# Four attention layers on one core: slot 0's text norm by a Gram matrix, slot 6's full softmax in the tail of layer 0, and a new order of the early transfers

## The edit

- Slot 0's text in SBUF is no longer loaded. A new hop G in the filling multiplies the context by itself into the 256 by 256 Gram matrix of the keys (upper block triangle, off-diagonal block doubled), ScalarE copies it once and GpSimd three times more. The text product of slot 0 then gives probabilities times Gram matrix, with the second half of keys on 141 columns instead of 269; ScalarE copies the 13 columns, and VectorE multiplies the 252 others by `rows` and sums them to the squared norm.
- `rows` has three buffers of a quad instead of two; the third lies in the memory of layer 3's weights.
- In slot 0 the copy of the image scores goes from VectorE to ScalarE. In slots 1 to 3 the image maximum of each unit is left out, and two reductions over the copied image scores take its place in each group of maxima.
- FULL, PT and SEM of slot 6 move from slot 4 to the tail after slot 3; SEMT stays.
- On SyncE the stores and stacks of batch 1 come ahead of the contexts of batches 2 and 3 and of other loads, and the two text transfers of batch 0 (512 and 496 KB) are gone.

```diff
-    "filling": dict(K=[1], Q=[2], NORM=[0], V=[7]),
+    "filling": dict(K=[1], Q=[2], NORM=[0], G=[6], V=[7]),
...
+TAIL = {16: ("FULL", 6), 18: ("PT", 6), 19: ("SEM", 6)}
...
+            if (kind, next2) not in TAIL.values():
+                keys[kind] = [(kind, next2)]
...
+        keys["G"] = [("G", 0)]
...
-    return [5] if 0 <= s < B else [6, 5, 3, 2] if s == SLOTS else [5, 6] if s < 0 else [6, 5]
+    return [5] if 0 <= s < B else [5, 6, 2, 3] if s == SLOTS else [5, 6]
...
+            if s == B - 1:
+                for h in sorted(TAIL):
+                    self.hop[TAIL[h]] = (n, 5, used[5])
+                    used[5] += 1
...
-        rows = shared[:].rearrange("p (j q h t) -> p j q h t", j=2, q=QT, h=4)
+        quad_rows = QT * 4 * T
+        rows = [x.rearrange("p (q h t) -> p q h t", q=QT, h=4)
+                for x in (shared[:, 0:quad_rows], shared[:, quad_rows:2 * quad_rows],
+                          last_weights[:].rearrange("p i x -> p (i x)")[:, 0:quad_rows])]
...
+                if b == 1:
+                    sp.wait_ge(text_zeroed, 1)
...
+                if s == NL - 2:
+
+                    sp.wait_ge(y_copied, H * QT)
...
-            sp.wait_ge(text_zeroed, 1)
-            load_text(0)
             load(identb[:], "identb", loaded_late)
             load(spatial[:], "spatial", loaded_late)
             first_to_stack()
-            for b in range(2, B):
+            keys_to_stack(1)
+            load_ctx(sp, 2)
+            load_x(sp, 2)
+            queries_to_stack(1)
+            load_text(1)
+            keys_to_stack(2)
+            for b in range(3, B):
                 load_ctx(sp, b)
                 load_x(sp, b)
             load(bo[:], "bo", loaded_late)
             load(ipmask[:], "ipmask", loaded_late)
             load(wvip[:], "wvip", loaded_w[0])
             load(wo[:], "wo", loaded_wo)
-            keys_to_stack(1)
-            queries_to_stack(1)
+            queries_to_stack(2)
             sp.dma_start(wq[:, 1:NL], t["wq"][:, 1:NL]).then_inc(loaded_wq[1], 16)
             load_later(0)
-            load_text(1)
-            keys_to_stack(2)
-            queries_to_stack(2)
...
-                    pe.wait_ge(loaded_text[batch(s) % 2], 32 * (batch(s) // 2 + 1))
+                    if s:
+                        pe.wait_ge(loaded_text[s % 2], 32 * (s // 2 + s % 2))
+                    else:
+                        taken(pe, ("G", 0))
+                if (s, h) == (0, 1):
+                    pe.wait_ge(gram_copied, 1)
...
-                        ins = mm(out[:, 0:E + COLS], probs[:, n % 8, c, qt * P:(qt + 1) * P],
-                                 text[:, batch(s) % 2, n % RING, c, 0:E + COLS], start=(c == 0), stop=(c == KT - 1))
+                        first = 0 if s else c * P
+                        ins = mm(out[:, first:E + COLS], probs[:, n % 8, c, qt * P:(qt + 1) * P],
+                                 text[:, batch(s) % 2, n % RING, c, first:E + COLS], start=(c == 0), stop=(c == KT - 1))
...
+                elif kind == "G":
+                    out = begin(key)
+                    for c in range(KT):
+                        for e in range(2):
+                            ins = mm(out[:, c * T + c * P:(c + 1) * T], ctxT[:, e, b * T + c * P:b * T + (c + 1) * P],
+                                     ctxT[:, e, b * T + c * P:(b + 1) * T], start=(e == 0), stop=(e == 1))
...
                         text_product(s, h)
+                        if h in TAIL:
+                            hop(TAIL[h])
...
+                copy(s_ip[:, 0, qt].rearrange("p (s e) n -> p s e n", e=2)[:, 2 * j:2 * j + 2, half, :],
+                     source[:].rearrange("p (s t) -> p s t", s=2)[:, :, T - NIP0:T])
+                if j >= 3:
+
+                    act.wait_ge(y_copied, (4 * (j - 3) + half + 3) * QT)
...
+                        copy(taken_out[:, qt, h], bank[TEXT_BANKS[m % len(TEXT_BANKS)]][:, E:E + COLS]).then_inc(y_squared, 1)
+                        continue
...
+                elif kind == "G":
+                    act.wait_ge(hop_full, n + 1)
+                    act.wait_ge(text_zeroed, 1)
+                    for c in range(KT):
+                        for k in range(c, KT):
+                            words = P - NIP0 * c
+                            ins = copy(text[0:words, 0, 0, c, k * P:(k + 1) * P],
+                                       src[0:words, c * T + k * P:c * T + (k + 1) * P], 2.0 if k > c else None)
+                    ins.then_inc(hop_taken[hb], 1)
...
-                mark(nc.vector.tensor_reduce(raw, src[:, :, 0:SEGS[0][0][1]], AX.X, ALU.max, negate=True), "row")
-                nc.vector.tensor_copy(s_ip[:, 0, qt].rearrange("p (s e) n -> p s e n", e=2)[:, 2 * j:2 * j + 2, half, :],
-                                      src[:, :, T - NIP0:T]).then_inc(s_free, 1)
-                marked("row")
+                nc.vector.tensor_reduce(raw, src[:, :, 0:SEGS[0][0][1]], AX.X, ALU.max, negate=True).then_inc(s_free, 1)
+                dve.wait_ge(s_free, n + 1)
...
-                runs = {0: [(0, 1), (1, 2)], 1: [(0, 1)], 2: [(0, 1), (1, 2)], 3: [(0, 1), (1, 3), (3, 4)]}[l]
+                runs = {0: [(0, 1)], 1: [(0, 1)], 2: [(0, 1), (1, 2)], 3: [(0, 1), (1, 3), (3, 4)]}[l]
...
+                        words = SEGS[0][0][1]
+                        y = bank[TEXT_BANKS[m % len(TEXT_BANKS)]][:, 0:words]
+                        nc.vector.tensor_tensor_reduce(out=y, in0=y, in1=rows[h // 4 % 3][:, qt, h % 4, 0:words],
+                                                       scale=1.0, scalar=0.0, op0=ALU.mult, op1=ALU.add,
+                                                       accum_out=norm2[:, 0, qt, h:h + 1]).then_inc(y_copied, 1)
+                        continue
...
+                    if layer(a) == 0:
+                        heads = slice(2 * j0, 2 * j1)
+                        for qt in range(QT):
+                            image = s_ip[:, batch(a), qt].rearrange("p (s e) n -> p e s n", e=2)[:, :, heads]
+                            most = negmax[:, a % 2, qt, H:2 * H].rearrange("p (e s) -> p e s", e=2)[:, :, heads]
+                            ins = nc.vector.tensor_reduce(most, image, AX.X, ALU.max, negate=True)
+                        link(ins)
...
-                        if h == H - 4:
+                        if h == H - 5:
                             for key in parts_at(B * H):
                                 hop(key)
+                        if h in TAIL and TAIL[h][0] == "FULL":
+                            hop(TAIL[h])
+                        if h - 1 in TAIL and TAIL[h - 1][0] == "FULL":
+                            full_stage(TAIL[h - 1], 1)
+                            full_stage(TAIL[h - 1], 2)
...
+                        taken(pool, ("G", 0))
+                        for c in range(KT):
+                            words = P - NIP0 * c
+                            first = text[0:words, 0, 0, c, c * P:E].unsqueeze(1).broadcast_to([words, RING - 1, E - c * P])
+                            ins = nc.gpsimd.tensor_copy(text[0:words, 0, 1:RING, c, c * P:E], first)
+                        ins.then_inc(gram_copied, 1)
```

More of the change, by code:

```diff
@@ L270, in hops @@
         for kind in ("FULL", "PT", "SEM", "SEMT"):
-            keys[kind] = [(kind, next2)]
+            if (kind, next2) not in TAIL.values():
+                keys[kind] = [(kind, next2)]
     if last is not None:
@@ L369, in __init__ @@
                     used[bank] += 1
+                    n += 1
+            if s == B - 1:
+                for h in sorted(TAIL):
+                    self.hop[TAIL[h]] = (n, 5, used[5])
+                    used[5] += 1
                     n += 1
@@ L442, in program @@
         bo = sb("bo", [HALF, NL, 2])
-        wk = [sb(f"wk{l}", [P, len(SEGS[l]), 2, C]) for l in range(NL)]
-        wv = [None] + [sb(f"wv{l}", [P, len(SEGS[l]), 2, C]) for l in range(1, NL)]
+        wk = [sb(f"wk{l}", [P, len(SEGS[l]), 2, C]) for l in range(NL - 1)]
+        wv = [None] + [sb(f"wv{l}", [P, len(SEGS[l]), 2, C]) for l in range(1, NL - 1)]
+        last_weights = sb("last_weights", [P, 2, len(SEGS[-1]) * 2 * C])
+        for weights, i in ((wk, 0), (wv, 1)):
+            weights.append(last_weights[:, i].rearrange("p (g e c) -> p g e c", g=len(SEGS[-1]), e=2))
         wvip = sb("wvip", [P, 2, C])
@@ L553, in program @@
         rows_ready = sem("rows_ready")
+        gram_copied = sem("gram_copied")
         hop_taken = {i: sem(f"hop{i}_taken") for i in (5, 6, 2, 3)}
@@ L856, in rows_turned @@
                             ins = nc.tensor.transpose(out[:, c * S + qt * P:c * S + (qt + 1) * P],
-                                                      rows[:, h // 4 % 2, qt, h % 4 + i, c * P:(c + 1) * P], ident[:])
+                                                      rows[h // 4 % 3][:, qt, h % 4 + i, c * P:(c + 1) * P], ident[:])
                     ins.then_inc(st_full, 1)
@@ L1216, in exponentials_by_row @@
```

(20 more changed lines are left out.)

## The computation

```python
probs_t = jax.nn.softmax(scores_t, axis=-1)            # (B, 20, 256 queries, 252 keys)
text_out = jnp.einsum('bhst,bhtd->bhsd', probs_t, v_t)
qsem = jnp.einsum('bhst,bte->bhse', probs_t, text_ehs) # 256 features per query and head
qsem = _l2norm(qsem)
sem = jnp.einsum('bhse,bne->bhsn', qsem, _l2norm(ip_ehs))
fused = attn_scores + SEM_SCALE * sem                  # softmax over the 4 image keys
```

```python
text_probs = jax.nn.softmax(jnp.einsum('bqc,bkc->bqk', q, k_text) * scale, axis=-1)
q_sem = jnp.einsum('bqk,bkc->bqc', text_probs, text)
sem = jnp.einsum('bqc,bnc->bqn', q_sem, ip) * scale
```

## The kernel as it stood

| | |
|---|---|
| time, median of 3 runs | 626.79 us (624.75 to 627.04) |
| the profiled execution | 623.39 us, of which the profile shows a span of 621.6 us |
| busy: PE, DVE, ACT, POOL | 553.0, 391.8, 397.2, 152.9 us |
| granted TensorE clock, mean | 0.964 of full speed |
| slot 0 and 1, 0 to 120 us: PE busy in each 10 us | 8.6, 8.2, 9.4, 10.0, 8.5, 10.0, 10.0, 9.2, 8.7, 10.0, 9.4, 9.7 |
| the same, DVE | 2.5, 8.1, 4.7, 3.5, 3.8, 5.4, 4.1, 6.6, 5.6, 6.4, 8.4, 6.4 |
| granted clock in 40 to 50 and 50 to 60 us | 0.88, 0.95 (1.00 in the other stretches up to 280 us) |
| granted clock in 280 to 290 and 290 to 300 us | 0.65, 0.50 |
| ScalarE's square of one text product (L1257), and its accumulator read, 75 to 115 us | 368 ns, 194 ns |
| VectorE, per unit of layer 0: maximum (L1491), image maximum (L1491), copy of image scores (L1495), 75 to 115 us | 672, 156, 159 ns |

### Profiler output for the unedited kernel

How to read it: one execution, slowest core, us unless ns; L and a number is a source line. 1 busy time by engine, 2 the same in 40 slices (tenths; PEclk the granted TensorE clock), 3 DMA queues, 4 the chain that set the end, 5 groups by cost and what they waited for, 6 DMA issues and landing times.

```text
span 621.6 us, 12418 instructions
## 1 busy us (share of the span) xinstructions
PE 553.0 (89%) x4140; PEld 364.8 (59%) x4140; DVE 391.8 (63%) x1585; ACT 397.2 (64%) x1003; POOL 152.9 (25%) x257
## 2 busy tenths in 40 slices
PE   8899989999999999997778868879898899888886
PEld 4667656676777777773444535446555565554544
DVE  4534557665455455437766998987767868778123
ACT  3875646655676568557755778876657766656762
POOL 5213012000200020014344576651311211112111
PEclk9998999999999999996886999899989999999999
DMA  7866244500450040005022141432432524210100
GB/s 201 189 157 176 61 87 102 129 4 21 141 128 8 17 111 7 8 17 116 8 67 62 35 102 56 88 98 67 111 78 71 131 51 111 69 28 12 27 2 21
DMA packets 61260, 46.31 MB, mean 74 GB/s; under 512 B 4482, under 2 KB 59722, under 8 KB 61198
## 3 DMA queue, kind: packets, MB, share of 16 engines
q1 hardware_dynamic: 60334, 44.81, 29.8%
q10 hardware_dynamic: 864, 0.71, 0.5%
HBM read 27.95 MB, written 17.55 MB: 73 GB/s over the span
## 4 chain that ended last, share of the span: by engine, by line
PE 61%; DVE 21%; ACT 10%; issue 5%; POOL 2%; DMA 1%; SPq 0%; DVEq 0%; ACTq 0%
PE bank L958 21%; DVE negmax L1491 8%; PE bank L966 8%; PE bank L871 5%; PE bank L927 5%; PE bank L987 4%; PE bank L1022 4%; ACT probs L1210 4%; PE bank L839 4%; DVE bank L1518 3%; DVE bank L1506 2%; PE bank L934 2%; DVE rest L1632 2%; PE bank L856 1%; PE bank L1058 1%
## 5 line engine op out<-in xcount | busy, mean ns | idle before, releaser
L1491 DVE TENSOR_REDUCE negmax<-bank 128x2 f32<-128x154 f32 (+3 forms) x600 | 187.5, 366 | 19.3 <-PE bank L839 18.7
L1210 ACT ACTIVATE probs<-bank 128x512 f32<-128x512 f32 x260 | 142.9, 595 | 46.8 <-PE bank L871 28.0
L958 PE MATMUL bank<-early_late,probs 128*128 128x269 f32 x640 | 167.7, 405 | 1.9 <-DVE parts_out L1529 1.7
L958 PEld LDWEIGHTS bank<-early_late,probs 128*128 128x128 f32 x640 | 115.9, 191 | 37.5 <-issue 11.0
L1257 ACT ACTIVATE bank<-bank 128x256 f32<-128x256 f32 x160 | 59.6, 373 | 60.9 <-PE bank L958 60.0
L871 PE MATMUL bank<-qstack,kstack 54*128 54x256 bf16 (+1 forms) x600 | 60.8, 280 | 34.2 <-ACT probs L1210 12.9
L871 PEld LDWEIGHTS bank<-qstack,kstack 54*128 54x128 bf16 (+1 forms) x600 | 18.9, 94 | 82.8 <-ACT probs L1210 46.1
L839 PE MATMUL bank<-kstack,qstack 48*128 48x256 bf16 x624 | 64.9, 278 | 2.0 <-issue 1.5
L1835 POOL TENSOR_TENSOR shared<-shared 128x512 f32<-128x512 f32 x40 | 51.4, 1287 | 54.6 <-ACT shared L1186 54.6
L1813 POOL TENSOR_TENSOR early_late<-vals_wide,colscale 128x26 f32<-128x26 f32 x80 | 17.2, 237 | 188.4 <-PE bank L958 184.7
L1529 DVE COPY parts_out<-bank 128x13 f32<-128x13 f32 x160 | 24.4, 167 | 55.1 <-ACT bank L1257 54.3
(11 more groups left out here) (132 smaller groups left out, 762.9 us busy)
## 6 DMA issues: line engine op xcount, KB each, us to landing
kstack<-k_dram SPq DMA_DIRECT2D x32, 240.0 KB
qstack<-q_dram SPq DMA_DIRECT2D x32, 240.0 KB, 4.4
k_dram<-ksplit SPq DMA_DIRECT2D x16, 240.0 KB, 3.8
q_dram<-qsplit SPq DMA_DIRECT2D x16, 240.0 KB, 2.3
k_dram<-ksplit SPq DMA_DIRECT2D x16, 160.0 KB, 2.7
q_dram<-qsplit SPq DMA_DIRECT2D x16, 160.0 KB, 2.0
early_late<-in_text SPq DMA_DIRECT2D x4, 512.0 KB
early_late<-in_text SPq DMA_DIRECT2D x4, 496.0 KB
```

Source lines behind the costliest of these rows:

```text
L958: ins = mm(out[:, 0:E + COLS], probs[:, n % 8, c, qt * P:(qt + 1) * P], text[:, batch(s) % 2, n % RING, c, 0:E + COLS], start=(c == 0), st ...
L1210: nc.scalar.activation(dst, source, ACT.Exp, scale=SCALE).then_inc(probs_ready, 1)
L1491: return nc.vector.tensor_reduce(dst[:, :, g:z], src[:, :, lo:hi].rearrange("p s (g k) -> p s g k", g=z - g), AX.X, ALU.max, negate=True)
```

## On the chip

Slower: a run takes 0.64% more time than it did.

The changed kernel takes 628.23 us (median of 12 runs, 624.96 to 632.89), the kernel before beside it 624.38 us (12 runs, 621.21 to 629.0). The ratio is 1.0064, with a 95% interval of 1.0038 to 1.0089: slower by 0.6%, where 1.7% faster had been forecast. Medians and ranges take in every execution, ratios leave out those over 1.5% slower than the fastest of the same kernel. The profiled execution has a span of 626.3 us, against 621.6.

What follows compares the result with a forecast made beforehand. The prediction took TensorE to bound layer 0 and summed 6 + 3 + 1 + 2.5 - 1.5 = 11 us, from 626.8 to 616 us, with 607 to 623.5 us as the range.

Steps and rivals of the forecast that it cites:

- the second: Before slot 1's first scores: the 1.50 us wait and the half-clock text product behind it shrink, about 3 us gained.
- The Gram form: Slot 0's text product: 9 us saved over 20 heads, VectorE's delays eat 3 us, gain 6 us.
- Fewer small steps of VectorE in slots 1 to 3: Slots 1 to 3, where VectorE delays TensorE around 100 us: gain 1 us.
- ScalarE's work in the filling: Filling: three Gram copies and eight small copies on ScalarE, just where it feeds the transposes, lose 1.5 us.
- Slot 6's softmax in the tail: Slot 4: FULL, PT and SEM leave a congested stretch for a tail with both engines idle enough, gain 2.5 us.

## Review

### Why the prediction was wrong

The forecast was 616 us, 11 us faster than the 626.8 us of three earlier runs; measured was 0.64% slower (ratio 1.0064, interval 1.0038 to 1.0089), 628.2 against 624.4 us.

**The main cause: one load that got stuck behind stores.** The change puts the key stores and stack loads of batch 1 ahead of the loads of context 2 and x 2 (the inputs of batch 2) in SyncE's queue. The stores wait for the split keys, so the context, which waits for nothing, was issued at 31.63 us instead of 21.32, and TensorE stood still for 3.33 us; behind that its granted clock fell to 1.2 GHz, and a text product took 3.10 instead of 1.65 us. With this order alone put into the kernel before, it ran at 1.0075 (1.005 to 1.0101), as slow as with the whole change. With context 2 and x 2 moved ahead again and all else left as changed, it ran at 0.993 (0.9905 to 0.9956). The step of the prediction that failed is the second, "batch 1's stacks arrive earlier, so about 3 us go": it read the new order only for what moves forward (the stacks of batch 1) and not for what moves back. The rows that would have told were in the trace of the kernel before: context 2 issued at 21.32 us, the key stores only at 25.98, the stack load at 34.53, and the key projection of batch 2 started at 33.48 us.

By the rule in the Trainium skill, page "DMA: Bandwidth & Descriptors", section "Rules for kernel authors", a DMA is to be issued early and its semaphore waited on late; the traces agree, as the same load, issued at 20.28 us with context 2 moved ahead again, landed 7.3 us later with nobody waiting, and issued at 31.63 us it landed in 5.1 us and cost TensorE 3.33.

**The gain that this step forecast was right.** That the earlier stacks remove TensorE's wait of 1.50 us and the half clock behind it, some 3 us, is shown: with the new order but context 2 ahead, the kernel before started the exponential scores of slot 1 at 86.83 instead of 89.45 us and ran at 0.9975 (0.9952 to 0.9997).

**The Gram form, forecast at 6 us, was over-valued.** It is the largest term, and the reason why even with the load ahead the gain was some 4 us and not 11. The text product alone shrinks as forecast, from 2.08 to 1.65 us. I had put 3 us down to VectorE's delays and kept 6 of 9. VectorE's extra work was sized well: two times 439 + 141 ns instead of two times 0.16 us, 0.8 us more per head. What failed is the step from there to TensorE's delay. In the crowded steps of slot 0 a text bank is freed only behind a maximum of 0.67 us and VectorE's sum, and the next row maximum, for which ScalarE's exponentials wait, comes behind both. The product from end to end took 2.27 us with its wait, against 2.17 us for the long form, and a wait for the exponentials was 0.86 us instead of 0.40. From the first text product to the last before slot 1 the Gram form had saved 0.8 us, and in its trace a stretch at half clock at 86 us took 1.4. With context 2 ahead in both, slot 3 was entered at 207.3 us with the Gram form and at 206.0 without; without that stretch, which may be chance, the two are level. So the term of 6 us measured between -1 and 0 in the traces. That VectorE is the pace is shown by its sum cut to 16 columns, with the others left out of the norm: slot 3 was entered at 200.5 us, of which 4.6 us are VectorE's. The ratios (0.993 with the Gram form, 1.001 without) point the other way, but they compare executions at different clocks: at a mean granted clock of 0.963 or more the two kernels took 618.4 to 621.5 and 618.7 to 621.2 us. Why most executions without the form ran at a lower clock stays open.

The Trainium skill, page "VectorE: DVE Perf Modes", section "Two Vector instructions with no wait between them", says that an operation that writes out its accumulator is two instructions; the trace agrees, with 439 ns for the sum and 141 for the read behind it.

**The smaller terms.** Fewer small steps of VectorE in slots 1 to 3, forecast at 1 us: the kernel with all but the Gram form entered slot 3 at 206.0 us, the one with the order alone (context 2 ahead) at 207.0. Of this 1.0 us, 0.9 is there when slot 1's exponential scores start (85.96 against 86.83), so it arose beside slot 0. There VectorE works ahead on slot 1's maxima, but slot 0's image copy had gone to ScalarE as well, and the second trace had a wait of 0.60 us at 28.6 us that the first has not. The term is not shown by itself. ScalarE's work in the filling, forecast at 1.5 us lost, cost 0.1: from ScalarE's first key split to the first text product it is 17.60 us instead of 17.46.

**Slot 6's softmax in the tail, forecast at 2.5 us, was worth nothing that can be measured.** The changed kernel without the move ran at 1.006 (1.0033 to 1.0087), with it at 1.0064. From the start of the tail to slot 4's first exponential scores the changed kernel's trace has 10.3 us (272.24 to 282.54) instead of the 8.3 of before (267.71 to 275.99); from there to step 12 of slot 4 it has 23.3 instead of 25.8. So the work did leave a congested stretch. But the prediction took both engines for idle enough in the tail, and there TensorE's only wait was one of 0.86 us: the moved work took 2.8 us of TensorE, and the tail grew by 2.0. And in slot 4 the freed time fell to the next waits: a wait for ScalarE's probabilities, behind its table loads of 1.28 us, grew from 1.20 to 3.74 us. The step that failed took TensorE's wait of 3.49 us as something that goes with the softmax, while the waits that stay name VectorE's maxima and ScalarE's probabilities, which slot 4 has with or without it.

### What to carry to other kernels

- When the order of one issuing queue changes, list for each transfer that moves back when its data is needed, and whether something now ahead of it waits for computed data. A load that waits for nothing goes ahead of a store that does; here the place of two issues of 0.6 us each decided between 0.7% faster and 0.6% slower.
- A shorter matmul whose bank is freed by a busier VectorE is worth what the chain to the freed bank leaves of it: add up that chain for one step, over all of VectorE's work between the scores and the release, and ask what VectorE does next and who waits for it.
- Work moved into a stretch where its engine hardly waits costs its length there less those waits (here 2.8 us of work, 2.0 us more time); it pays only if the stretch it leaves was bound by that work.

### What the runs showed that was not expected

Kernels that run the same instructions from slot 3 on differ there by several us. The kernel before took 411.8 us from slot 3 to the end in its trace; with the new order of the queue alone it took 417.3, and with that order but context 2 ahead 414.3. The granted clock goes with it. The rows are TensorE's, its weight loads', VectorE's, ScalarE's and GpSimd's busy time in 280 to 420 us, then the granted clock, the busy share of the DMA engines and GB/s, in this order of the kernels:

```profile
280.00:420.00 140.00, 109.27 (x971) 63.35 (x970) 114.98 (x439) 99.38 (x206) 74.53 (x81) 0.88 0.30 70
```

```profile
280.00:420.00 140.00, 114.77 (x918) 65.35 (x918) 110.93 (x431) 95.19 (x199) 71.20 (x75) 0.80 0.28 61
```

```profile
280.00:420.00 140.00, 111.94 (x962) 64.36 (x962) 114.08 (x438) 98.10 (x202) 72.31 (x80) 0.85 0.31 69
```

In slots 4 to 6 TensorE has waits of 1 to 4 us, and in some stretches behind them runs at 1.2 GHz. Which of the waits are followed by such a stretch differs from kernel to kernel and from run to run, up to some 7 us in all. So 2 us won in slot 0 need not show at the end, and a difference of that size between two kernels is read from the milestones in front of such a stretch, or between executions of like granted clock, and not from the medians alone. The kernel with VectorE's sum cut to 16 columns shows it: its median was 619.5 us beside 619.7 with the full sum, but at a clock of 0.961 or more it took 614.6 to 617.0 us, where the full sum took 618.4 to 621.5 at 0.963 or more. What decides which wait is followed by it was not tried.
